# Layer 1 experts: gather per tile for both halves, weighted tables made after the comparisons and turned inside the expert rounds

**Profiler page.** The page is one execution under the profiler, slowest core; times in us unless marked ns, Lnnn a source line. Parts: engine busy times, 40 slices in busy tenths (PEclk is TensorE's granted clock), DMA queues, the critical chain, the costliest instruction groups (busy, mean ns, idle before and its releaser), DMA issues. The chain is left out here.

```text
span 961.3 us, 10174 instructions; the slowest of 8 cores (956.7 to 961.3 us)
## 1 busy us (share of the span) xinstructions
PE 565.4 (59%) x2670; PEld 303.1 (32%) x2670; DVE 680.5 (71%) x1981; ACT 423.5 (44%) x1072; POOL 299.0 (31%) x291
## 2 busy tenths in 40 slices
PE   4499669648445577988888967647961000000475
PEld 2367543227323122322333323424640000000264
DVE  4721447360375899999898894597757999999655
ACT  3244148414214334544545542235744666666112
POOL 0000000021000997977887770140014222210100
PEclk9789869859765698999898998779985555555555
DMA  9400230000003976877555530000000000000100
GB/s 277 137 1 1 63 112 1 1 0 2 1 1 96 238 210 173 198 168 191 163 181 138 147 104 0 1 0 1 2 1 1 1 0 1 1 1 1 44 1 11
DMA packets 27218, 64.21 MB, mean 67 GB/s; under 512 B 3724, under 2 KB 6680, under 8 KB 27032
## 3 DMA queue, kind: packets, MB, share of 16 engines
q1 hardware_dynamic: 27160, 63.56, 24.5%
HBM read 62.37 MB, written 0.79 MB: 66 GB/s over the span
## 5 line engine op out<-in xcount | busy, mean ns | idle before, releaser
L1467 POOL TENSOR_TENSOR L_W<-l2a_in_row,l2a_uT 128x512 f32<-128x512 f32 x128 | 161.3, 1289 | 54.6 <-DMA l2a_in_row<-l2a_row_store 54.6
L1693 DVE TENSOR_TENSOR_SCAN L_W<-psum,L_W 128x1024 f32<-128x1024 f32 (+1 forms) x84 | 147.3, 1773 | 15.6 <-ACT psum L1423 14.2
L1329 PE MATMUL psum<-l2a_products,ident 128*128 128x512 f32 x256 | 129.8, 632 | 0.0
L2184 ACT ACTIVATE l3a_ring<-l3a_pre 128x32 f32<-128x32 f32 x512 | 105.7, 232 | 49.9 <-DVE l3a_pre L2233 49.9
L1423 ACT ACTIVATE psum<-l2a_deltaT,side_by_side 128x511 f32<-128x511 f32 x128 | 83.9, 683 | 97.6 <-DVE L_W L1693 97.6
L2233 DVE TENSOR_TENSOR_SCAN l3a_pre<-psum,l3a_ring 128x64 f32<-128x64 f32 x512 | 120.8, 278 | 5.0 <-POOL l3a_ring L2194 0.8
L2170 PE MATMUL psum<-turned,l3a_xr 128*128 128x128 f32 x8 | 2.1, 441 | 157.9 <-DVE l3a_xr L2245 157.9
L1479 POOL TENSOR_TENSOR l2a_products<-L_W,l2a_out_row 128x512 f32<-128x512 f32 x52 | 66.3, 1276 | 45.8 <-DVE L_W L1693 44.1
L2194 POOL TENSOR_TENSOR l3a_ring<-l3a_x_in,side_by_side 128x256 f32<-128x256 f32 x64 | 39.0, 622 | 90.0 <-DVE l3a_pre L2233 78.7
L1329 PEld LDWEIGHTS psum<-l2a_products,ident 128*128 128x128 f32 x256 | 50.3, 202 | 47.0 <-issue 42.0
L1024 POOL CAST l1b_ones<-ones 128x128 bf16<-128x128 f32 x1 | 0.3, 289 | 187.1 <-SPq L934 187.1
(11 more groups left out here) (548 smaller groups left out, 1209.9 us busy)
## 6 DMA issues: line engine op xcount, KB each, us to landing
l2a_in_row<-l2a_row_store SPq DMA_DIRECT2D x64, 512.0 KB, 4.4
l2a_out_row<-l2a_row_store SPq DMA_DIRECT2D x52, 256.0 KB, 4.4
side_by_side<-in_side_by_side_dram SPq DMA_DIRECT2D x1, 2321.0 KB
L_W<-in_L_ffn_W_dram SPq DMA_DIRECT2D x1, 2048.0 KB
L_W<-in_L_ffn_wi_dram SPq DMA_DIRECT2D x1, 2048.0 KB, 10.6
l0a_wmod<-in_L_wmod_dram SPq DMA_DIRECT2D x4, 384.0 KB, 8.0
l3b_mask<-_ffn_attention_mask_dram SPq DMA_DIRECT2D x1, 1024.0 KB, 5.0
turned<-in_turned_dram SPq DMA_DIRECT2D x1, 512.0 KB, 6.5
```

The costliest lines, as they stand in the source:

```text
L1329: ins = nc.tensor.matmul(total[:, :], m.ident[:, :], products[:, p % SUMMED, i, :], start=(p == 0 and i == 0), stop=(p == PAIRS - 1 and i ...
L1467: nc.gpsimd.tensor_tensor(inputs[:, n % INPUTS, :], in_row[:, p % LOADS_IN, n % 2, :], uT[:, :], ALU.mult)\
L1693: nc.vector.tensor_tensor_scan(state[p % STATES][:, rows, :].rearrange(both), decay[:, rows, :].rearrange(both), inputs[:, at + rows.start ...
L2184: nc.scalar.activation(ring[:, (t + 1) % RING, own, 0], pre[:, own, 1], ACT.Tanh).then_inc(step_done[c], 1)
```

**Old kernel.**

- median of 3 runs: 969.76 us (966.3 to 995.44)
- profiled execution: 963.08 us
- its span, slowest core: 961.3 us
- PE busy: 565.4 us (59%)
- DVE busy: 680.5 us (71%)
- ACT busy: 423.5 us (44%)
- POOL busy: 299.0 us (31%)

**Computes.**

```python
def _routing(xg, w_router):
    logits = jnp.einsum('gth,he->gte', xg, w_router)
    probs = jax.nn.softmax(logits, axis=-1)
    _gate, idx = jax.lax.top_k(probs, NUM_SELECTED)
    ...
    dispatch = jax.nn.one_hot(priority, EXPERT_CAPACITY, dtype=xg.dtype)
    combine = probs[..., None] * dispatch
    return (dispatch, combine)
...
dispatch, combine = _routing(xg, w_router)
expert_in = jnp.einsum('gth,gtec->gech', xg, dispatch)
h = jax.nn.gelu(jnp.einsum('gech,ehf->gecf', expert_in, wi))
expert_out = jnp.einsum('gecf,efh->gech', h, wo)
out = jnp.einsum('gech,gtec->gth', expert_out, combine)
```

**Patch.** TensorE goes over the tiles once and gathers both halves from each as soon as it is there. GpSimd starts on the weighted tables when all four comparisons are done. The eight turns of half a table move from before the expert rounds to the end of rounds 0 to 7, and the copies of the turned tables move from ScalarE to VectorE. All arithmetic stays as it is.

```diff
@@ -956,26 +956,27 @@
                         ins = nc.tensor.matmul(bank[5][:, at:at + E], ones[:, :], choice[:, g * GT + k, 0, :],
                                                start=(k == 0), stop=(k == GT - 1))
                 ins.then_inc(counted, 1)
-                for half in range(2):
-                    for j in range(NT):
-                        pe.wait_ge(sent_ready, j + 1)
+                for j in range(NT):
+                    pe.wait_ge(sent_ready, j + 1)
+                    for half in range(2):
                         ins = nc.tensor.matmul(bank[half][:, :], m.h[:, j, :], sent[:, j, 4 * half:4 * half + 4, :],
                                                start=(j == 0), stop=(j == NT - 1))
-                    ins.then_inc(rows_made, 1)
-                for j in range(NT):
-                    pe.wait_ge(comb_ready, j + 1)
-                    for half in range(2):
-                        k = 2 * j + half
-                        if j == 0:
-                            pe.wait_ge(rows_ready, half + 1)
-                        else:
-                            pe.wait_ge(combT_ready, k - 1)
-                        for e in range(4):
-                            ins = nc.tensor.transpose(bank[half][:, e * P:(e + 1) * P], comb[:, j % 2, 4 * half + e, :],
-                                                      m.ident[:, :])
-                        ins.then_inc(comb_turned, 1)
+                        if j == NT - 1:
+                            ins.then_inc(rows_made, 1)
+
+                def turn_table(k):
+                    pe.wait_ge(comb_ready, k // 2 + 1)
+                    if k >= 2:
+                        pe.wait_ge(combT_ready, k - 1)
+                    for e in range(4):
+                        ins = nc.tensor.transpose(bank[k % 2][:, e * P:(e + 1) * P], comb[:, k // 2 % 2, 4 * (k % 2) + e, :],
+                                                  m.ident[:, :])
+                    ins.then_inc(comb_turned, 1)
+
                 for e in range(E + 1):
                     if e < E:
+                        if e % 4 == 0:
+                            pe.wait_ge(rows_ready, e // 4 + 1)
                         if e >= 2:
                             pe.wait_ge(hidden_ready, e - 1)
                         for f in range(FC):
@@ -991,6 +992,10 @@
                             ins = nc.tensor.matmul(bank[4 + k % 2][:, 0:P], hidden[:, k % 2, f, :], w['L1_wo'][:, k, f, :],
                                                    start=(f == 0), stop=(f == FC - 1))
                         ins.then_inc(expert_made, 1)
+                    if e == 0:
+                        pe.wait_ge(rows_ready, 2)
+                    if e < 2 * NT:
+                        turn_table(e)
                 pe.wait_ge(expert_ready, E)
                 pe.wait_ge(combT_ready, 2 * NT)
                 for j in range(NT):
@@ -1008,10 +1013,6 @@
                 for half in range(2):
                     act.wait_ge(rows_made, half + 1)
                     nc.scalar.activation(rows[:, 4 * half:4 * half + 4, :], bank[half][:, :], ACT.Copy).then_inc(rows_ready, 1)
-                for k in range(2 * NT):
-                    act.wait_ge(comb_turned, k + 1)
-                    nc.scalar.activation(combT[:, k // 2, 4 * (k % 2):4 * (k % 2) + 4, :], bank[k % 2][:, :], ACT.Copy)\
-                        .then_inc(combT_ready, 1)
                 for e in range(E):
                     act.wait_ge(hidden_made, e + 1)
                     if e >= 2:
@@ -1024,8 +1025,8 @@
                 nc.gpsimd.tensor_copy(ones[:, :], m.ones[:, :])
                 nc.gpsimd.tensor_copy(upto[:, :], m.upto[:, :]).then_inc(constants_ready, 1)
                 pool.wait_ge(probs_ready, 1)
-                for j in range(NT):
-                    pool.wait_ge(sent_ready, j + 1)
+                pool.wait_ge(sent_ready, NT)
+                for j in range(NT):
                     if j >= 2:
                         pool.wait_ge(comb_turned, 2 * (j - 1))
                     nc.gpsimd.tensor_tensor(comb[:, j % 2, :, :], sent[:, j, :, :],
@@ -1095,9 +1096,14 @@
                 for j in range(NT):
                     nc.vector.tensor_tensor(sent[:, j, :, :], bc(m.count_up[:, 0:P].unsqueeze(1), [P, E, P]),
                                             bc(place[:, j, :].unsqueeze(2), [P, E, P]), ALU.is_equal).then_inc(sent_ready, 1)
-                for e in range(E):
-                    dve.wait_ge(expert_made, e + 1)
-                    nc.vector.tensor_copy(results[:, e, :], bank[4 + e % 2][:, 0:P]).then_inc(expert_ready, 1)
+                for e in range(E + 1):
+                    if e >= 1:
+                        dve.wait_ge(expert_made, e)
+                        nc.vector.tensor_copy(results[:, e - 1, :], bank[4 + (e - 1) % 2][:, 0:P]).then_inc(expert_ready, 1)
+                    if e < 2 * NT:
+                        dve.wait_ge(comb_turned, e + 1)
+                        nc.vector.tensor_copy(combT[:, e // 2, 4 * (e % 2):4 * (e % 2) + 4, :], bank[e % 2][:, :])\
+                            .then_inc(combT_ready, 1)
                 dve.wait_ge(out_made, 1)
                 dve_add_gated(dve, nc, m, L, y[:, :, :], bank[6][:, :].rearrange("p (j c) -> p j c", c=P))
```

**Forecast.** The stage was taken to end when TensorE's last products can start, after serial gathering, turning and expert rounds. Gains of 3.9 + 6.2 - 4.6 + 0.9 = 6.4 us take 966.3 to 960 us, 8 times in 10 between 954 and 967.

**Outcome.** The edit saved 0.91% of the run time.

The kernel takes 959.87 us (median; 955.46 to 964.76), the kernel before 969.7 us. The ratio is 0.9909 with a 95% interval of 0.9887 to 0.9931: a gain of 0.7 to 1.1%, clear of noise and well under 2%. The ratio leaves out the slow executions (such as 995.44 us of the kernel before), so it isn't the quotient of the two medians. The profiled execution took 955.95 us, with a span of 954.2 us on its slowest core, core 1; the profile of before shows core 3. The stage starts a little earlier or later on each core, so only distances inside it are compared.

A forecast was written before the change was run, and what follows sets the result against it.

The forecast's parts named there:

- Gather: Row gathering before the expert rounds: TensorE never waits, 16 passes end near 216.3, not 220.15; about 3.9 us gained.
- Turning: Table turns before the expert rounds: their 6.2 us leave, 4.6 us come back inside the rounds; 1.6 us gained.
- Gelu's table: First expert round: ScalarE's Gelu table load, which held it up by about 0.9 us, hides behind the first turn.
- VectorE's copies: Expert rounds: VectorE's added copy of turned tables, about 0.69 us, fits into a round of some 2.3 us.
- the feared way to a slower kernel: Expert rounds: GpSimd and VectorE hold each other up, TensorE's clock stays slow, rounds grow 14 us; 974 us, slower by over 2%: 0.05 chance at most 0.02.

**Why the prediction was right, and where its terms were off.**

The main cause of the gain of about 0.9%: two stretches of the stage of layer 1's experts were shortened, one in which TensorE waited for VectorE's dispatch tables, and one in which it turned the weighted tables and waited for them. From the first comparison, with which VectorE makes the first dispatch table, to the end of the gather it took 13.61 us before and 10.56 after; from there to the last products 22.25 and 18.81 (means over the cores). With the new order of the gather alone (each tile feeds both halves at once) the first stretch fell to 10.46 us and the second stayed at 22.25; with the turns alone moved into the expert rounds, the second fell to 18.81 and the first stayed at 13.67.

- **The time and its direction.** Forecast were 960 us and a gain of 6.4 us inside the stage; measured were 959.87 us and 6.5 us inside the stage. The single terms were less exact, and their errors cancelled. That the time was met to 0.2 us is luck: the forecast took its 6.4 us from 966.3 us, the lowest of the three times then known, and from their median of 969.76 the same terms give 963.4.
- **Gather, forecast 3.9 us, measured 3.05.** The new length was right: the gather was to end near 216.3, which is 10.5 us after the first comparison, and the cores took 9.85 to 11.06. The mis-sized part is the length before: it was read from the profiled core, 14.35 us, the longest of the eight, whose mean is 13.61. Three cores had only 12.6; on the other five, TensorE's clock also fell behind its wait for the fourth table.
- **Which edit does it.** The forecast gave two reasons why TensorE never waits: comparisons unslowed by GpSimd, and four passes for each tile. Either one is enough in the mean. The order alone gave 10.46 us with comparisons of 8.03 us in all; GpSimd's late start alone gave 10.48 us with comparisons of 4.63. Both together gave 10.56. A tile in the old order fed two passes of 0.86 us, 1.7 us of work against up to 2.92 us for the next tile; doubling the work or shortening the supply each closes that hole. The doubled work is only just enough: four passes are 3.4 us of work at the clock of the first ones, but 1.7 us at the full clock (0.43 us each). On the cores whose clock rose earliest the gather ended after 10.07 us with slowed comparisons and after 9.85 with unslowed ones.
- **Turning, forecast 1.6 us net, measured 2.9.** The turns of the weighted tables were to leave their own stretch and to cost their busy time there, 4.6 us, inside the rounds. The rounds went from 1.79 to 2.22 us (averages of five), so four turns cost 0.44 us, and eight such groups 3.5 us. A group shows 0.60 us busy, but the next products start 0.43 us after it does: in an unbroken stream its end runs beside what follows. The stretch they left was 6.2 us, and the first round starts 0.16 us before the gather ends, since the rows of the first half are copied while the second half's last passes run: 6.2 + 0.16 - 3.5 = 2.9.
- **Gelu's table, forecast 0.9 us, measured 0.6.** The 1.28 us load now runs beside the first turn and the second expert's products, but TensorE still waits 0.28 us for the first Gelu, where it waited 0.86. The kernel before, core 3, for this wait and for a round of 1.79 us:

```profile
229.18 1.16 PE L991 MATMUL psum<-L_W,l1b_hidden 128*128 128x128 f32 x8 [0.86 <-ACT l1b_hidden L1019]
...
231.06 1.06 PE L991 MATMUL psum<-L_W,l1b_hidden 128*128 128x128 f32 x8
...
232.85 1.06 PE L991 MATMUL psum<-L_W,l1b_hidden 128*128 128x128 f32 x8
```

- **VectorE's copies** (0.69 us, with 0.29 for an expert's result) fit in a round of 2.22 us, as forecast. TensorE runs through the rounds at a granted clock of 1.00, so the feared way to a slower kernel, table making and copies that hold the rounds up at the slow clock, didn't open:

```profile
210.30:221.30 11.00, 9.76 (x17) 4.10 (x18) 4.59 (x4) 0.60 (x1) 3.75 (x2) 0.70 0.00 0
221.30:240.10 18.80, 18.14 (x161) 17.76 (x160) 7.87 (x16) 6.55 (x10) 3.79 (x2) 1.00 0.01 2
```

These are stretches of the kernel after, core 1 (length, then busy time of PE, weight loads, DVE, ACT and POOL, granted clock, DMA share and GB/s): in the rounds, TensorE is busy for 18.14 of 18.80 us.

What stays open: the ratio of 0.9909 would be some 8.8 of 969.7 us (6.7 to 11.0 by its interval), and the stage explains 6.5. From the next stage's start to the end the median core took 703.7 us before and 702.3 after. In the profiled executions of the three kernels with the turns moved it took 702.3 to 702.8 there, and in those of the three with the turns in their old place 703.7 to 704.1. No instruction of that part differs, and its 1.4 us were not traced to a cause.

**What to carry to other kernels.**

Where one engine makes tiles and another uses them, compare the time of the next tile with the work that one tile gives: use a tile for all it is good for before waiting for the next, and a slower maker may then cost next to nothing (here nothing in the mean, and 0.2 us on the cores whose clock rose earliest). Work that only has to be ready at the end belongs in the rounds of a loop if its engine's spacing there is small, and its price is the growth of the round (0.44 us for four turns here), not the busy time that it shows (0.60). Read a stretch on all cores before taking its length as the base of a forecast: the slowest core of a profile can be the extreme of that stretch too.

**What the runs showed of the hardware that was not expected.**

**On five of eight cores the starved TensorE lost its clock.** On core 3 of the kernel before, stretches, with TensorE's rows alone (length, busy time, granted clock, DMA share, GB/s):

```profile
207.10:210.90 3.80, 3.77 (x4) 0.51 0.00 0
211.00:212.20 1.20, 1.12 (x2) 1.00 0.00 0
212.20:213.90 1.70, 0.01 (x1) 1.00 0.00 0
213.90:217.40 3.50, 3.50 (x5) 0.55 0.00 0
217.40:220.10 2.70, 2.70 (x8) 0.95 0.00 0
```

The clock rose from 1.2 to 2.4 GHz after the first burst. While TensorE waited 1.7 us for the fourth tile it was still at 2.4 in the records, and then the next 3.5 us of passes ran near 1.2 GHz, 0.86 us each in place of 0.43. Core 1 got its tiles at the same distances:

```profile
214.17 1.76 PE L962 MATMUL psum<-l1b_sent,h 128*128 128x512 f32 x2 [0.19 <-DVE l1b_sent L1096]
217.01 4.56 PE L962 MATMUL psum<-l1b_sent,h 128*128 128x512 f32 x10 [1.08 <-DVE l1b_sent L1096]
```

Its clock rose only within the second burst (0.63 there, 1.00 behind it), so the burst took longer and the wait was 1.08 us. Its clock stayed up, and its gather ended 12.65 us after the first comparison in place of 14.35. Five cores went the way of core 3 and three that of core 1, and so it was with the turns alone moved. So the wait cost more than its own length on five cores. In the four kernels whose passes run in one piece, the clock rose once on every core and stayed up to the end of the gather. That the wait brings the fall is inferred from this pattern.

**Two engines that share a way into memory.** A comparison that starts while GpSimd weights a table takes up to 2.92 us, alone 1.22 us; GpSimd's own product takes up to 2.87 us beside comparisons and 1.90 alone. On core 3 of the kernel before (durations in ns, min/median/max):

```profile
L1031 POOL TENSOR_TENSOR l1b_comb<-l1b_sent,l1b_probs x4: 1896/2314/2872, 207.2 to 223.5; 128x1024 f32<-128x1024 f32 x4
```

The excesses, 1.70 and 0.97 us, are of the size of waiting for the rest of the other's instruction: the third comparison starts 1.83 us before the first table is done, and the second table 1.12 us before that comparison is. The Trainium skill, "SBUF — State Buffer", section "Who interferes with whom", says that a VectorE instruction with two inputs in SBUF contends with a GpSimd instruction that reads SBUF, and that the shared ports are an exclusive lock. The traces agree: with GpSimd started after the comparisons, all four comparisons took 1.22 us.
